# Decoder layer on eight cores: autocorrelation from two shared cosine tables and a one-row product, in place of three tables

**Trace summary.** One profiled execution on the slowest core, in us unless ns is written; L12 is line 12 of the kernel. 1 busy time (PEld: TensorE's weight loads), 2 busy tenths in 40 slices (PEclk: granted clock), 3 DMA queues, 4 the chain that ended last, 5 costly groups with the idle time before them and its releaser, 6 DMA issues.

```text
span 76.1 us, 1485 instructions; the slowest of 8 cores (75.0 to 76.1 us)
## 1 busy us (share of the span) xinstructions
PE 67.8 (89%) x543; PEld 56.6 (74%) x545; DVE 41.0 (54%) x111; ACT 46.6 (61%) x118; POOL 32.1 (42%) x21
## 2 busy tenths in 40 slices
PE   3999997999999999999989999999999999999000
PEld 1359776879589989989979886878855999986000
DVE  1120199485665923343249538765047827899960
ACT  6132656764778169799997799990005786876010
POOL 6800000020019951966917909999920004950000
PEclk9999999999999999999999999999999999999998
DMA  1989999999999999963999999810000000000004
GB/s 14 228 188 261 293 275 293 326 329 289 345 339 345 329 343 329 323 226 66 263 422 356 314 243 220 295 56 0 9 0 0 0 0 0 0 0 0 0 0 138
DMA packets 4434, 14.20 MB, mean 186 GB/s; under 512 B 972, under 2 KB 1868, under 8 KB 4172
## 3 DMA queue, kind: packets, MB, share of 16 engines
q1 hardware_dynamic: 4284, 13.99, 59.1%
q10 hardware_dynamic: 144, 0.13, 0.5%
HBM read 13.79 MB, written 0.26 MB: 185 GB/s over the span
## 4 chain that ended last, share of the span: by engine, by line
PE 67%; DVE 17%; ACT 8%; issue 3%; DVEq 0%
PE bank L247 14%; PE bank L376 12%; PE bank L225 7%; PE bank L469 5%; PE bank L272 5%; PE bank L349 4%; PE bank L254 4%; PE bank L323 2%; PE bank L371 2%; PE bank L358 2%; ACT bank L618 2%; ACT WOH L600 2%; PE bank L473 2%; DVE CORR L920 2%; ACT VB L634 1%
## 5 line engine op out<-in xcount | busy, mean ns | idle before, releaser
L702 POOL TENSOR_TENSOR WOL<-WO,WOH 128x1536 fp32r<-128x1536 f32 x4 | 13.9, 3464 | 7.7 <-ACT WOH L600 7.7
L247 PE MATMUL bank<-XT,WQ 128*128 128x128 f32 x72 | 8.5, 275 | 0.0
L247 PEld LDWEIGHTS bank<-XT,WQ 128*128 128x128 f32 x72 | 8.3, 192 | 0.0
L527 ACT ACT_TABLE_LOAD x6 | 7.7, 1283 | 0.8 <-PEq L1004 0.7
L272 PE MATMUL bank<-BUSY 128*128 128x512 bf16 x20 | 6.7, 480 | 1.3 <-DVE BUSY L758 1.2
L714 POOL TENSOR_TENSOR PA<-Hb,A 128x344 f32<-128x344 f32 x3 | 3.6, 1229 | 8.2 <-DVE Hb L925 8.2
L706 POOL TENSOR_TENSOR W13L<-W,WKVR 128x688 fp32r<-128x688 f32 (+1 forms) x2 | 6.3, 3159 | 0.1
L600 ACT ACTIVATE WOH<-WO 128x1536 fp32r<-128x1536 f32 x4 | 5.9, 1484 | 0.1
L618 ACT ACTIVATE bank<-bank,nb 128x128 f32<-128x128 f32 x16 | 5.4, 337 | 0.6 <-DVE nb L831 0.5
L831 DVE TENSOR_REDUCE nb<-bank 128x4 f32<-128x512 f32 x4 | 2.8, 692 | 5.1 <-PE bank L349 5.1
L272 PEld LDWEIGHTS bank<-BUSY 128*128 128x128 bf16 x22 | 2.3, 113 | 4.3 <-issue 1.9
(11 more groups left out here) (175 smaller groups left out, 173.3 us busy)
## 6 DMA issues: line engine op xcount, KB each, us to landing
WQ<-in_wqT SPq DMA_DIRECT2D x4, 768.0 KB, 13.5
WO<-in_woT SPq DMA_DIRECT2D x4, 768.0 KB, 20.2
W<-in_w SPq DMA_DIRECT2D x1, 1376.0 KB, 7.0
A<-in_a SPq DMA_DIRECT2D x1, 1376.0 KB, 13.4
WKV<-in_wkT SPq DMA_DIRECT2D x3, 256.0 KB, 6.2
WKV<-in_wvT SPq DMA_DIRECT2D x2, 384.0 KB, 8.1
W<-in_w2T SPq DMA_DIRECT2D x1, 768.0 KB, 9.6
IT<-in_inv SPq DMA_DIRECT2D x1, 512.0 KB, 8.3
```

What stands on the lines that cost most here:

```text
L247: ins = pe.matmul(dst[:, m * P:(m + 1) * P], wts(k, m), act[:, k, :], start=i == 0, stop=i == KD - 1)
L527: act.activation(junk[:, n, :], epsb[:], func)
L702: pool.tensor_tensor(WOL[:, v], WO[:, v], WOH[:, v].bitcast(F32), ALU.subtract).then_inc(wo_lo, 1)
```

**Timings so far.**

- median of 2 runs: 78.06 us (77.84 to 78.28)
- the profiled execution: 77.91 us, span of its slowest core (core 0) 76.1 us
- spans of cores 0 to 7: 76.1, 75.9, 75.3, 75.0, 75.3, 75.6, 75.4, 75.3 us
- mean granted TensorE clock: 0.981 to 0.996 of full speed
- busy share of the span: TensorE 89%, ScalarE 61%, VectorE 54%, GpSimd 42%
- chain that ended last: TensorE 67%, VectorE 17%, ScalarE 8%, issue 3%

**Reference program.**

```python
def _L0_attn_ref(x):                       # x: (16, 64, 512)
    f = jnp.fft.rfft(xh, axis=-1)
    corr = jnp.fft.irfft(f * jnp.conj(f), n=L, axis=-1)
    weights, delay = jax.lax.top_k(corr, 6)
    tmp_corr = jax.nn.softmax(weights, axis=-1)
    idx = (init_index + delay[..., None]) % L
    return jnp.sum(take_along_axis(xh, idx) * tmp_corr[..., None], axis=-2)
...
x = _layernorm(x + _L0_attn_ref(x))
x = _layernorm(x + _L0_xattn_ref(x, ctx_4096, Wq, Wk, Wv, Wo))
x = _layernorm(x + _L0_ffn_ref(x, w1q, a1, b1, w3q, a3, b3, w2q, a2, b2))
```

**Change tried.** The correlation tables become two in place of three: the even one, which now serves SQ[0] and SQ[1], and the odd one. Each is padded from 129 to 144 columns, so that a partition's row is 2 x 144 x 4 = 1152 bytes in place of 3 x 129 x 4 = 1548, and the load 144 KB in place of 193.5 KB. What table 1 had of its own in row 0 is added by a third product of the even group: the one row of SQ[1] that holds the Nyquist square (contraction over 1 partition) with a row NYQ of 129 values, 0 at even and -2/512 at odd lags. Two memsets of VectorE on that one partition write NYQ ahead of the fold of x. NYQ takes 520 bytes of each partition, CT 396 fewer.

```diff
@@ dft_tables
     ce = np.cos(2 * np.pi * np.outer(2 * g, n) / D) * weight
-    ci = np.cos(2 * np.pi * np.outer(2 * g, n) / D) * weight
-    ci[0] = (-1.0) ** n
     co = np.cos(2 * np.pi * np.outer(2 * g + 1, n) / D) * 2.0
     co[:, LAGS - 1] = 0.0
-    corr = np.stack([ce, ci, co], 1) / D
+    corr = np.zeros((P, 2, LAGS_PAD))
+    corr[:, 0, 0:LAGS], corr[:, 1, 0:LAGS] = ce / D, co / D
@@ tiles
-        IT, CT, EYE = sb("IT", [KD, HALF]), sb("CT", [3, LAGS]), sb("EYE", [P])
+        IT, CT, EYE = sb("IT", [KD, HALF]), sb("CT", [2, LAGS_PAD]), sb("EYE", [P])
...
+        NYQ = sb("NYQ", [LAGS + 1])
@@ TensorE
             pe.wait_ge(loaded["ctab"], 16)
             pe.wait_ge(squared, 1)
-            pe.matmul(corr_b[0][:, 0:LAGS], SQ[:, 0, :], CT[:, 0, :], start=True, stop=False)
-            pe.matmul(corr_b[0][:, 0:LAGS], SQ[:, 1, :], CT[:, 1, :], start=False, stop=True).then_inc(corr_ps, 1)
+            pe.matmul(corr_b[0][:, 0:LAGS], SQ[:, 0, :], CT[:, 0, 0:LAGS], start=True, stop=False)
+            pe.matmul(corr_b[0][:, 0:LAGS], SQ[:, 1, :], CT[:, 0, 0:LAGS], start=False, stop=False)
+            pe.wait_ge(nyquist_set, 2)
+            pe.matmul(corr_b[0][:, 0:LAGS], SQ[0:1, 1, :], NYQ[0:1, 0:LAGS], start=False, stop=True).then_inc(corr_ps, 1)
             pe.wait_ge(squared, 2)
-            pe.matmul(corr_b[1][:, 0:LAGS], SQ[:, 2, :], CT[:, 2, :], start=True, stop=False)
-            pe.matmul(corr_b[1][:, 0:LAGS], SQ[:, 3, :], CT[:, 2, :], start=False, stop=True).then_inc(corr_ps, 1)
+            pe.matmul(corr_b[1][:, 0:LAGS], SQ[:, 2, :], CT[:, 1, 0:LAGS], start=True, stop=False)
+            pe.matmul(corr_b[1][:, 0:LAGS], SQ[:, 3, :], CT[:, 1, 0:LAGS], start=False, stop=True).then_inc(corr_ps, 1)
@@ VectorE
             dve.memset(BUSY[:], 0.0).then_inc(busy_set, 1)
 
+            pairs = NYQ[0:1, :].rearrange("p (n a) -> p n a", a=2)
+            dve.memset(pairs[:, :, 0], 0.0).then_inc(nyquist_set, 1)
+            dve.memset(pairs[:, :, 1], -2.0 / D).then_inc(nyquist_set, 1)
+
             mark(dve.memset(CORR[:, D:D + 2], LOW))
```

More of the change, by code:

```diff
@@ L37 @@
 LAGS = D // 4 + 1
+LAGS_PAD = 144
 HALF = D // 2
@@ L162, in decoder_layer @@
             sem("x2_ps"), sem("x2t_out"), sem("row_folded"), sem("centred"), sem("x2n_done"), sem("low_prods"), sem("low_summed"), sem("xf_ps"), sem("xf_hi"), sem("xf_lo"), sem("ta_ps"), sem("ts_hi"), sem("ts_lo"), sem("b13_hi"), sem("b13_lo"))
-        x_neg = sem("x_neg")
+        x_neg, nyquist_set = sem("x_neg"), sem("nyquist_set")
         bs_cleared, bs_spread = sem("bs_cleared"), sem("bs_spread")
```

**Outcome.** Run time stayed within half a per cent, up by 0.34%.

| | before | after |
|---|---|---|
| device time, median | 77.91 us (42 runs, 77.50 to 79.42) | 78.22 us (43 runs, 77.74 to 79.90) |
| ratio, 95% interval | | 1.0034 (1.0019 to 1.0048) |
| profiled execution, span of its slowest core | 77.91 us, 76.1 us (core 0) | 77.99 us, 76.2 us (core 3) |
| busy share: TensorE, ScalarE, VectorE, GpSimd | 89, 61, 54, 42% | 89, 61, 54, 42% |

The change costs 0.34%, 0.27 us: a small loss, clear of the scatter and far inside 2%.

The account below looks back on a forecast made before the run. The bound was the chain of waits through TensorE (spectra, correlation products, VectorE's peak search); core 0 pays 0.22 us less 0.12 of gap, load 0, so +0.10 us, core 1 0.0: 78.1 us, range 77.7 to 78.5, within 2% at 0.94.

Parts of the forecast that it names:

- what the product costs: TensorE's even group: one added product costs 0.22 us, since one row of contraction should not make 129 streamed columns cheaper.
- that the shorter load wins nothing: Table load, 49.5 KB less: about 0.2 us won on core 1, nothing on core 0, the slowest, which shows no wait.
- the slack of the odd products: Core 0, before the odd products: a 0.34 us step awaiting the second square takes up about 0.12 us of the product.
- a delay here reaches the end: Correlation to kernel end: core 1 begins lag assembly 0.21 us ahead of core 0, and its span is 0.2 us shorter.
- the even copy stays hidden: Copy of the even part: comes 0.22 us later, still ending about with the odd products.
- The strongest way to a slower end: Shorter load doesn't help the slowest core, VectorE waits last for the even copy: 0.3 to 0.5 us lost, 78.5 us.
- the memsets cost nothing: VectorE's start: the two memsets lie in its wait for x and cost nothing.

**Why the prediction was right on the end and wrong on two of its terms.**

**The outcome.** The change made the kernel 0.34% slower (1.0019 to 1.0048), about 0.27 us, from 77.91 to 78.22 us. The main cause is the one-row product: added by itself to the kernel before, with its three tables kept, it cost 0.61% (1.0037 to 1.0085), 0.5 us. The shorter load by itself, with that product left out, gave 0.47% back (0.9925 to 0.9982), 0.37 us. I had forecast 78.1 us, between 77.7 and 78.5, and no change by 2%, and the time lies there. The two parts alone add up to 0.14%, which their intervals do not tell from 0.34%. I had added up +0.10 us, +0.22 for the product, - 0.12 for a gap that takes part of it up and 0 for the load. By what was measured it should have been about +0.6 for the product, - 0.1 for the gap and - 0.2 to - 0.4 for the load (the products began 0.22 us earlier in the profile after; 0.37 us came back with the load alone). Two terms were wrong, in opposite directions, and that they nearly cancelled is luck.

**Wrong: what the product costs.** I priced it as one more product in a row, 0.22 us. It made the stretch from the first correlation product to VectorE's first lag operation 1.88 us where the squares were ready early before in 1.27: 0.61 us. The products around it contract over 128 partitions, this one over 1. Before its weights load, and again before those of the next product, about 0.2 us pass: the weight loads come 0.43 and 0.41 us apart in place of 0.22, and load and matmul start together, where among equal products the load starts 0.11 us early. With the same product made over all 128 partitions (zeros in 127 of them) and the same semaphore wait, the steps were 0.23 and 0.22 us and the stretch 1.50 us. Over 32 partitions they were 0.43 and 0.41 again. So the price is 0.22 us for the product and 0.2 us at each of the two borders.

A hint was in the trace before, on core 0:

```profile
7.50 0.14 PEld L225 LDWEIGHTS bank<-FOLD,DT 128*64 128x64 f32 x1
...
7.81 0.30 PEld L292 LDWEIGHTS bank<-CT,SQ 128*128 128x128 f32 x2 [0.17 <-issue]
...
38.54 0.42 PEld L358 LDWEIGHTS bank<-EYE,PX 128*128 128x128 f32 x4 [0.54 <-DVE PX L839]
38.93 0.97 PEld L349 LDWEIGHTS bank<-KC,QC 96*128 96x128 f32 x8
39.82 2.76 PEld L247 LDWEIGHTS bank<-XT,WQ 128*128 128x128 f32 x24
```

A record names the form of the tile, rows by columns of the array that a product uses (128*64, 128*128). The weight loads of products with a 128 by 64 tile follow each other every 0.11 us, and the first one with a 128 by 128 tile behind them comes 0.31 us after the last, with 0.17 us of idle time that no semaphore explains ("issue"). The prediction did not look at it. That it is the same cost, 0.2 us for a change of tile form, fits but was not tested. Fewer rows alone do not cost it: the 96-row products of the attention stand between 128-row ones, and all their records start about 0.1 us apart, at both borders too (4 in 0.39 us, 8 in 0.89 us). Which rows between 32 and 96 begin to cost was not tried.

The Trainium skill, in "TensorEngine Tiling (Array Packing)" under Key Properties, says that "Changing tiling mode (not just tile) drains the TensorE"; the 0.43 and 0.41 us for 1 and 32 rows against 0.22 us for 128 agree with it. In "TensorE: Matmul & The Clock Gate", in the table under "Why this matters for your kernels", it says that a single product over 32 rows takes as long as one over 128; the records agree for the product itself (0.48 us with 32 rows and 0.49 us with 128 where the product starts together with its weight load), but the step between products does not follow from that.

**Wrong: that the shorter load wins nothing.** The page before showed core 0 as the slowest, and core 0 did not wait for the tables, so I gave the load zero. With the load alone the kernel took 0.37 us less. The kernel's time is that of the slowest core of each execution, and which core that is changes. With the three tables and the product, the two slowest cores of the profiled execution, 77.3 and 77.1 us, were the two with the longest waits for the tables, 1.36 and 1.92 us before the first weight load; core 2, with 0.96 us, ended at 76.1. With two tables the first correlation product began at 7.39 us in the mean of the cores (with no third product) and 7.37 us (with 32 rows), with three at 7.91 us on the same chip. These are one execution each, and the wait for the tables is not the whole account: in the comparison itself the slowest profiled cores, core 0 before and core 3 after, waited for none. With the load alone the slowest core (76.4 us) owed its end to a later load, the weights Wo, for which ScalarE waited 1.67 us. The 49.5 KB stand ahead of that load in the queue as well. So the 0.37 us are shown, and by which wait they reach the end is only in part.

Whether it is the 49.5 KB or the form of the rows (1152 bytes in place of 1548) that brings the tables sooner was not tried apart. They landed after 4.6 us in place of 4.9 in the mean of the cores, 0.36 us apart before rounding, where the bytes at the rates of the trace make 0.19 to 0.27 us; but the cores of one execution differ by 1.0 to 1.4 us, so the two profiles can't tell more than the bytes from the bytes alone.

**Right: the slack of the odd products.** On five cores the first odd product waited 0.12 us for the second square before the change. The stretch grew by 0.50 us there, by 0.62 us on the other three: the wait took up its 0.12 us.

**Right: a delay here reaches the end.** In the execution with the product alone, core 7 began the lag assembly at 10.39 us and ended at 77.3, core 2 at 9.28 and 76.1: 1.11 us at the start, 1.2 us at the end. After the change the mean core began it 0.33 us later than before, and the kernel takes 0.27 us more. It holds as long as the core does not wait for Wo: with the load alone core 6 began at 8.57 and ended at 76.4, where core 3 began at 9.06 and ended at 75.9.

**Right: the even copy stays hidden.** It ended at 8.78 us on core 0, and VectorE was released at 9.22 us by the last odd product. It came later than I had said, though: 1.16 us after the first correlation product in place of 0.75, so 0.41 us and not 0.22, and the odd products moved back with it. The strongest way to a slower end that I had named, with this copy as the last thing VectorE waits for, did not happen.

**Right: the memsets cost nothing.** On core 0 they lie between 1.09 and 1.27 us, and VectorE waits for x until 3.64.

**What to carry to other kernels.**

A small product is priced by its neighbours: between products over 128 partitions, one over 1 or 32 costs three times its own time (0.61 us against 0.22 here), and filling the other rows with zeros takes 0.38 us of that away. Look for "issue" idle time of some 0.2 us at places where the tile form in the records changes. And a load that the slowest core of one profile doesn't wait for is not off the path when other cores wait for it: with a time that is the slowest of eight, read the waits for this load and for those behind it in the queue on all of them.

**What the runs showed of the hardware.**

- A change of a float32 product's rows from 128 to 1 or to 32 takes TensorE about 0.2 us, and as much back (steps of 0.43 and 0.41 us in place of 0.22), the same for 1 and 32 rows and, within 0.01 us, on every core. A change from 128 rows to 96 and back takes nothing that shows (0.10 and 0.11 us from record to record throughout).
- A semaphore wait that is long fulfilled costs nothing that shows between two products: 0.23 us with it, 0.22 us without.
- The landing of one table load differed between the cores of one execution: with three tables it came 5.1 to 6.4 us after the issue, where 193.5 KB at the 188 to 261 GB/s of the trace before make an estimated 0.8 to 1.1 us in all. Three cores did not wait for it, and on one TensorE's weight loads stood idle for 1.92 us.
